# Attention followed by a mixture of experts on one core: the last attention pass reordered, the first norm's shift moved into the last norm's bias

## The chip, the cores and the metric

One Trainium2 chip, one core of it. The metric is the device time of one execution in microseconds, the median of several runs.

## What is computed

For x of 2 x 1024 tokens and 256 channels the kernel computes, in fp32 accuracy,

```
x = x + layernorm(attention(layernorm(x)))
x = x + layernorm(moe(layernorm(x)))
attention: q = h Wq (32 heads of 64), k = h Wk, v = h Wv (8 groups), rotary on q and k,
  scores = 30 tanh((q k + alibi) / 8 / 30), causal softmax, context Wo + bo
moe: router softmax over 8 experts, the two best, weights renormalised;
  sum over experts of weight * down(silu(gate) * up) (176 hidden each)
  + sigmoid(h w) * down(silu(gate) * up) (704 hidden, shared)
layernorm(x) = (x - mean) / sqrt(var + 1e-5)
```

## The kernel before

Every fp32 product is made of three fp32r products, high by high, high by low and low by high (`three`, L455), so each operand is split into a high part (a cast) and a low part (a subtraction). All tensors that matter stay in SBUF; `yacc` holds the attention output (16 blocks of 128 tokens by 256), `X2` the input x again and then the sum of x and the normalised attention output, `XTh` and `XTl` the transposed normalised x in two parts.

**The attention pass.** A pass n = 2g + b is one group of heads g and one batch b; sixteen of them run, the inner ones in a hardware loop. A pass has two head pairs p, a pair has ten units v (`unit_pieces`, L54), so a pass has twenty units u. For each unit TensorE makes the scores (`scores`, L561) in one of two halves of PSUM banks 0 to 3, ScalarE applies tanh (`capped`, L876) and exp (`exponential`, L901), GpSimd masks the diagonal units (L1045) and sums some of them (L1054), VectorE sums the last three units of each pair (`diagonal_sums`, L1296), and TensorE multiplies by the values (`context`, L578). ScalarE's queue is: tanh of unit u+1, at some u a copy of the context to `CX` (L899), exp of unit u, and extras. tanh of unit u waits until the buffer of unit u - 5 has been summed (L881), so tanh of unit 12 waits for L1303 of unit 7. TensorE's loop (L673) issues for two units at a time: the scores three and four units ahead, row sums (`row_sums`, L601, four matmuls with ones), the context of both units, and a side step (`side`, L639). The row sums become reciprocals (`inverse_sums`, L1255) and scale the context (`normalise`, L1278, for the second half of the tokens, `normalise_in_psum`, L1267, for the first), which is split and projected (`project_out`, L616, 24 matmuls into banks 6 and 7, called SD or FY), and VectorE adds the result to `yacc` (`add_out`, L1317; semaphore `y_added`).

**The last pass (n = 15).** It has no next pass to prepare. Batch 0 is complete when the projection of pass 14, second half, is added, and this pass takes in its norms and its router. TensorE's side steps (L639 to L671): at unit 4 the projection of pass 14, second half; at p = 1, v = 5 and 6 the four transpose steps of batch 0's new x (two steps at each, and each step four 128x128 transposes, `transpose_x`, L464); at v = 7 and 8 the router's two halves (`router`, L480, six matmuls of 512 columns each); at v = 9 the router's logits turned by tokens (L490), the last row sums, and the projection of pass 15, first half. After the loop (L783 to L789): gate and up products of the first two hidden tiles (`first_gate_up`, L744, 12 matmuls each) and the projection of pass 15, second half.
VectorE in this pass (L1411 to L1460 with `early`): with p = 0 it adds the projection, takes the statistics of eight blocks (`attention_stats`, L1327), normalises the context, computes the norm's factors (`ln_factors`, L1150: 1/std with one Newton step, and `nbias` = -mean/std), normalises eight blocks of `yacc` in place (L1334), adds them to x (`new_x`, L1347, one instruction of 2048 elements) and only then makes the diagonal sums (L1303 to L1313). With p = 1 it takes the statistics of the new x, later the factors, and writes eight normalised blocks (`new_x_norm`, L1357). ScalarE computes the square roots (`roots`, L798) after the exp of units 8 and 15; each loads a table ahead and another behind. GpSimd clears `CT` and splits the first two tiles of the expert weights after unit 15 (L1114 to L1118), ahead of the sums of unit 16 and the mask of unit 17.

**The feed-forward part.** Four chunks of 512 tokens, 17 hidden tiles j of 128 each. Per tile TensorE makes gate and up (12 matmuls), the expert's weight per token (`gates`, L713, one matmul), and down (L720, 12 matmuls) of tile j - 2; ScalarE silu (L960) and the high part (L969); VectorE two products (L1491, L1493) and the low part (L1499). gate_up(j) waits for the products of tile j - 2. The first chunk also carries everything for batch 1: statistics, norm, new x, its norm, transposes, router, two best (`first_chunk`, L748 and L1503). The later chunks run in a hardware loop, and each carries the output norm of the chunk before (L1533 to L1539): `ln_factors`, then ScalarE's Identity with scale `rstd` and bias `nbias` (`normalised`, L803), then the sum with `X2` (`residual`, L1542).

The orders are written out by hand; semaphores tie the queues.

## Time and profile before

| | us |
|---|---|
| median of 3 runs (1271.06 to 1281.5) | 1273.74 |
| the profiled execution's own time | 1273.54 |
| its span, first to last instruction | 1271.8 |
| TensorE busy (matmuls) | 1204.5 (95%) |
| VectorE busy | 849.5 (67%) |
| ScalarE busy | 762.4 (60%) |
| GpSimd busy | 599.7 (47%) |

All times of the trace are counted from the start of the span. PE is TensorE, PEld its weight loads, DVE VectorE, ACT ScalarE, POOL GpSimd, SP SyncE. A fp32 matmul of the context or of the row sums stands as two instructions. An instruction's row gives its start, its duration, its line, what it writes and reads, and in brackets the idle time of its engine before it with what ended it. In the slices a digit is the busy share in tenths; PEclk is the clock that TensorE was granted, in tenths of full speed.

### The profile page before, as it was taken

How to read it: one execution, taken by the hardware profiler on the slowest of the kernel's cores; microseconds unless marked ns; L12 is line 12 of the kernel's file. 1: busy time of each engine (PE TensorE's matmuls, PEld its weight loads, DVE VectorE, ACT ScalarE, POOL GpSimd, SP SyncE). 2: the span in 40 equal slices, each digit the busy share in tenths (PEclk: the TensorE clock that was granted, in tenths of full speed). 3: DMA queues.
4: the chain of work that ended last, by engine and by line, in shares of the span. 5: the costliest groups of instructions: out<-in, count | busy, mean ns of one | idle time of the engine just before them, and what ended most of it. 6: DMA issues, size and time to landing. Idle time of an engine off the chain costs nothing.

```text
span 1271.8 us, 20873 instructions
## 1 busy us (share of the span) xinstructions
PE 1204.5 (95%) x6448; PEld 837.6 (66%) x6448; DVE 849.5 (67%) x1347; ACT 762.4 (60%) x976; POOL 599.7 (47%) x646
## 2 busy tenths in 40 slices
PE   5989999999999999999999999999588999999996
PEld 4764566666656666666666665656257878888886
DVE  7747668577586775766757768576769565554554
ACT  4466676676776767767667677677625444342433
POOL 2456655675756756676576575676603410000000
PEclk9998999999999999999999999999799999999998
DMA  4594442523524326234252351424012200000000
GB/s 161 223 284 121 93 100 55 130 51 91 125 47 109 70 71 141 49 91 89 55 138 49 91 116 47 110 61 107 1 63 71 87 1 18 1 16 0 0 16 17
DMA packets 56519, 100.68 MB, mean 79 GB/s; under 512 B 25449, under 2 KB 31977, under 8 KB 56073
## 3 DMA queue, kind: packets, MB, share of 16 engines
q1 hardware_dynamic: 56475, 100.14, 30.9%
q8 instruction: 23, 0.38, 0.1%
q14 instruction: 21, 0.17, 0.0%
HBM read 34.89 MB, written 14.81 MB: 39 GB/s over the span
## 4 chain that ended last, share of the span: by engine, by line
PE 79%; DVE 8%; issue 3%; ACT 3%; SPq 2%; POOL 2%; DMA 2%; ACTq 0%; POOLq 0%; DVEq 0%
PE PS L459 28%; PE PS L596 18%; PE PS L574 11%; PE PS L575 10%; PE PS L730 7%; PE PS L612 5%; DVE stats L1143 1%; SPq L368 1%; PE PS L717 1%; ACT PR L885 1%; ACT PR L905 1%; DVE yacc L1334 1%; POOL PR L1045 1%; DMA X<-in_x 1%; DVE XTl L1171 1%
## 5 line engine op out<-in xcount | busy, mean ns | idle before, releaser
L885 ACT ACTIVATE PR<-PS 128x1024 f32<-128x1024 f32 (+1 forms) x320 | 300.6, 939 | 249.9 <-PE PS L575 231.9
L905 ACT ACTIVATE PR<-PR 128x1024 f32<-128x1024 f32 (+1 forms) x320 | 312.9, 978 | 0.0
L596 PE MATMUL PS<-PR,VS 128*64 128x512 f32 (+3 forms) x1536 | 284.5, 498 | 5.9 <-POOL PR L1045 5.9
L574 PE MATMUL PS<-QSa,KKa 128*128 128x512 f32 (+3 forms) x768 | 269.5, 362 | 7.0 <-ACT PR L885 5.4
L575 PE MATMUL PS<-QSb,KKb 68*128 68x512 f32 (+3 forms) x768 | 256.3, 350 | 0.0
L1045 POOL TENSOR_SCALAR_AFFINE_SELECT PR<-PR 128x256 f32<-128x256 f32 x256 | 119.1, 479 | 199.7 <-ACT PR L905 199.7
L574 PEld LDWEIGHTS PS<-QSa,KKa 128*128 128x128 f32 x768 | 147.1, 192 | 85.7 <-ACT PR L885 43.3
L596 PEld LDWEIGHTS PS<-PR,VS 128*64 128x64 f32 x1536 | 99.6, 138 | 157.2 <-issue 130.6
L459 PE MATMUL PS<-XTh,WF 128*128 (+1 forms) x528 | 179.6, 401 | 2.2 <-DVE yacc L1493 1.9
L1054 POOL TENSOR_TENSOR sumf<-sumf,PR 128x512 f32<-128x512 f32 x128 | 160.8, 1285 | 9.6 <-ACT PR L905 9.6
L575 PEld LDWEIGHTS PS<-QSb,KKb 68*128 68x128 f32 x768 | 147.4, 192 | 14.3
L459 PEld LDWEIGHTS PS<-XTh,WF 128*128 128x128 f32 x528 | 100.3, 190 | 25.5 <-issue 2.9
L1054 POOL TENSOR_TENSOR sumf<-PR 128x512 f32<-128x512 f32 x64 | 81.3, 1290 | 75.7 <-ACT PR L905 75.7
L969 ACT CAST Hh<-yacc 128x512 fp32r<-128x512 f32 (+1 forms) x68 | 42.4, 623 | 113.1 <-DVE yacc L1493 113.1
L459 PE MATMUL PS<-XTl,WF 128*128 (+1 forms) x264 | 105.3, 399 | 0.0
L730 PE MATMUL PS<-WF,Hh 128*128 128x256 f32 (+1 forms) x544 | 102.2, 286 | 1.9 <-DVE Hl L1499 1.7
L1491 DVE TENSOR_TENSOR yacc<-PS,yacc 128x512 f32<-128x512 f32 (+1 forms) x68 | 46.9, 690 | 85.2 <-ACT yacc L960 85.0
L1324 DVE TENSOR_TENSOR yacc<-PS,yacc 128x1024 f32<-128x1024 f32 x29 | 35.5, 1225 | 96.2 <-PE PS L459 96.2
L730 PEld LDWEIGHTS PS<-WF,Hh 128*128 128x128 f32 (+1 forms) x544 | 89.3, 193 | 9.9 <-issue 3.5
L1261 DVE STREAM_TRANSPOSE EO<-PS 128x512 f32<-128x512 f32 x64 | 45.9, 717 | 72.1 <-PE PS L612 72.0
L960 ACT ACTIVATE yacc<-PS 128x512 f32<-128x512 f32 (+1 forms) x68 | 40.6, 596 | 74.2 <-PE PS L717 50.8
L730 PE MATMUL PS<-WF,Hl 128*128 128x256 f32 (+1 forms) x272 | 77.4, 285 | 0.0
(146 smaller groups left out, 2093.6 us busy)
## 6 DMA issues: line engine op xcount, KB each, us to landing
QSa<-ST SPq DMA_DIRECT2D x256, 128.0 KB, 2.4
QSb<-ST SPq DMA_DIRECT2D x128, 128.0 KB, 2.5
KKa<-ks_scratch SPq DMA_DIRECT2D x64, 128.0 KB
WFr<-in_wf SPq DMA_DIRECT2D x17, 384.0 KB, 3.0
ks_scratch<-ST SPq DMA_DIRECT2D x6, 1024.0 KB, 4.3
v_scratch<-V SPq DMA_DIRECT2D x2, 2048.0 KB, 8.0
KKb<-ks_scratch SPq DMA_DIRECT2D x32, 128.0 KB
VS<-v_scratch SPq DMA_DIRECT2D x16, 256.0 KB, 3.4
```

The lines of the kernel that those rows point to most:

```text
L459: mm = pe.matmul(dst, a, b, start=first and i == 0, stop=last and i == len(terms) - 1, **kw)
L574: pe.matmul(dst, KKa[b][:, keys], QSa[:, 2 * p + hh, q], start=True, stop=False)
L575: mm = pe.matmul(dst, KKb[b][0:68, keys], QSb[0:68, 2 * p + hh, q], start=False, stop=True)
L596: mm = pe.matmul(CTX[s0 // CH][DH * hh:DH * (hh + 1), s0 % CH:s0 % CH + w], VS[b][:, t, :], PR[:, u % NP, col:col + w], start=v in CHUNK_S ...
L612: mm = pe.matmul(SUM[c][DH * hh:DH * (hh + 1), :], ones[:], acc[:, hh, :], start=True, stop=True, skip_group_check=True)
L730: mm = pe.matmul(dst, a[units(j), j % NH, tok], w_[units(j), j, w], start=j == 0 and i == 0 and t % 2 == 0, stop=j == NT - 1 and i == 2, s ...
L885: act.activation(PR[:, u % NP, 0:w], SC[:, u % 2, 0:w], ACT.Tanh, scale=1.0 / (CAP * DH ** 0.5)).then_inc(tanh_done, 1)
L905: act.activation(PR[:, u % NP, 0:w], PR[:, u % NP, 0:w], ACT.Exp, scale=CAP).then_inc(exp_done, 1)
L1045: done = pool.affine_select(out=spot, in_=spot, compare_op=ALU.is_ge, fill=0.0, base=0, pattern=[[0, 2], [1, P]], channel_multiplier=-1)
L1054: pool.tensor_tensor(out, a, b, ALU.add).then_inc(pool_summed, 1)
L1261: own.add(dve.transpose(TS, SUM[c]))
L1491: own.add(dve.tensor_tensor(h, up, sg[units(j), j % 2, :], ALU.mult))
```

## The change

The first norm of the new x is no longer written out. With a = yacc, r = 1/std and s = -mean/std, `X2` becomes x + a r (one instruction per block, `scalar_tensor_tensor`), without s. Since s is one number per token, the norm of the new x does not see it; it is kept in a new tensor `shift` and added to the bias of the output norm, per chunk, by one addition over four columns. The second norm of the new x moves from VectorE to ScalarE (`new_x_normalised`, four Identity activations for half a batch), after the exp of units 17 and 19. The projection of pass 14's second half goes from unit 4 to unit 2. The statistics of the attention output are taken in two halves, the first ahead of that projection's addition. On TensorE the first two transpose steps go to v = 7; at v = 9, once all tanh are done, follow the first router half in bank 2, the other two transpose steps in banks 0 and 1, the row sums, the projection, and the second router half in bank 4. Turning the logits goes behind the first gate-up. The gates are turned for each half apart, the second half behind the second tile's gates, and VectorE reads it after the products of tile 1. Batch 1's norms in the first chunk change in the same way.

TensorE and ScalarE:

```diff
@@ router
-                split = NB // 2 + HB // 2 * (b + 1)
+                split = NB // 2 + (HB // 2 * (b + 1) if b > 0 else TPC // 2 * (c + 1))
@@ side
-                if (p, v) == ((1, 2) if more else (0, 4)) and not (first and b == 0):
+                if (p, v) == ((1, 2) if more else (0, 2)) and not (first and b == 0):
                     project_out(n - 1, 1, 1 + (1 - b), ropes)
-                if hoisted:
-                    if v in (5, 6):
-                        i = 2 * v - 10
-                        pe.wait_ge(y_added, J - 2)
-                        transpose_new_x(0, i, SD[:, 0, :], NB // 2 + i - 1)
-                        transpose_new_x(0, i + 1, SD[:, 1, :], NB // 2 + i)
-                    if v in (7, 8):
-                        router(0, v - 7, SD[:, 8 - v, :])
-                    if v == 9:
-                        router_by_tokens(0, SD[:, 0, :])
+                if hoisted and v == 7:
+                    pe.wait_ge(y_added, J - 2)
+                    for i in range(2):
+                        transpose_new_x(0, i, SD[:, i, :], NB // 2 + i - 1)
+                if hoisted and v == 9:
+                    pe.wait_ge(tanh_done, NU * B * G)
+                    router(0, 0, PS[:, 2, :])
+                    for i in range(2, 4):
+                        transpose_new_x(0, i, PS[:, i - 2, :], NB // 2 + i - 1)
                 if v == 9 and not more:
                     row_sums(n, p, 1)
...
-                    project_out(n, 0, 0, ropes, (1, 0) if hoisted else (0, 1))
+                    project_out(n, 0, 0, ropes)
+                if hoisted and v == 9:
+                    router(0, 1, CTX[0])
@@ first_chunk, TensorE
                         if j == 0:
-                            pe.wait_ge(y_added, J)
-                            for c in range(2):
-                                transpose_gates(0, c, SD[:, c, :])
-                            pe.wait_ge(cbT_read, 2)
+                            transpose_gates(0, 0, spare)
+                            pe.wait_ge(cbT_read, 1)
...
                         gates(0, j, FIRST_GATE_BANK[j])
+                        if j == 1:
+                            pe.wait_ge(y_added, J)
+                            transpose_gates(0, 1, SD[:, 1, :])
+                    if j == 2:
+                        pe.wait_ge(cbT_read, 2)
@@ after the passes
-            pe.wait_ge(tanh_done, NU * B * G)
             first_gate_up(0)
+            router_by_tokens(0, PS[:, 2, :])
             pe.wait_ge(split_done, M)
             pe.wait_ge(ctx_read, M)
+            pe.wait_ge(lg_read, 1)
             first_gate_up(1)
@@ ScalarE
+            def new_x_normalised(b, half):
+                t0 = HB * b + TPC * half
+                normalised(NX + 2 * b + 1, t0, lambda t: X2[:, t0 + t, :], lambda t: yacc[:, t0 + t, :], xn_ready)
...
-                            if u in (18, 19):
+                            if u == 17:
+                                new_x_normalised(0, 0)
+                            if u == 18:
                                 for i in range(2):
-                                    transposed(NB // 2 + 2 * (u - 18) + i, SD[:, i, :])
+                                    transposed(NB // 2 + i, SD[:, i, :])
+                            if u == 19:
+                                new_x_normalised(0, 1)
...
-            router_products(0, 0, SD[:, 1, :])
-            router_products(0, 1, SD[:, 0, :])
             context_copied(B * G, -1)
+            for i in range(2, 4):
+                transposed(NB // 2 + i, PS[:, i - 2, :])
+            router_products(0, 0, PS[:, 2, :])
+            router_products(0, 1, CTX[0])
...
-                if not started and j == 5:
+                if not started and j == 4:
                     roots(NX + 3, HB, HB)
...
+                        if j in (5, 6):
+                            new_x_normalised(1, j - 5)
```

VectorE (`attention_blocks`, `variances` and `new_x_stats` hold the statistics of before, cut apart):

```diff
@@ ln_factors
+                done = dve.scalar_tensor_tensor(out=into[:, c], in0=mv[:, c, 0], scalar=-1.0, in1=rstd[:, c],
+                                                op0=ALU.mult, op1=ALU.mult)
+                if moved is not None:
+                    own.add(done)
+                    own.wait()
+                    done = dve.tensor_tensor(into[:, c], into[:, c], moved, ALU.add)
+                done.then_inc(ln_ready, 1)
...
+            def attention_factors(b):
+                ln_factors(NX + 2 * b, HB * b, HB, into=shift)
+
+            def new_x(b, half):
+
+                dve.wait_ge(x2_in[b], 16)
+                dve.wait_ge(ln_ready, NX + 2 * b + 1)
+                for t in range(HB * b + TPC * half, HB * b + TPC * (half + 1)):
+                    own.add(dve.scalar_tensor_tensor(out=X2[:, t, :], in0=yacc[:, t, :], scalar=rstd[:, t:t + 1],
+                                                     in1=X2[:, t, :], op0=ALU.mult, op1=ALU.add))
...
+            def last_pass(n, b):
+
+                m = 4 * n
+                attention_blocks(0, 0)
+                inverse_sums(m - 1, 1)
+                normalise(n - 1, 1, 1 - b)
+                add_out(n - 1, 1 - b, 1)
+                attention_blocks(0, 1)
+                variances(0)
+                inverse_sums(m, 0)
+                normalise_in_psum(n, 0)
+                for k in range(3):
+                    diagonal_sums(n, 0, k)
+                attention_factors(0)
+                inverse_sums(m + 1, 1)
+                normalise(n, 0, b)
+                for half in range(2):
+                    new_x(0, half)
+                new_x_stats(0)
+                inverse_sums(m + 2, 0)
+                new_x_factors(0)
+                normalise_in_psum(n, 1)
+                diagonal_sums(n, 1, 0)
+                for i in range(2):
+                    transposed(NB // 2 + i, SD[:, i, :])
+                for k in (1, 2):
+                    diagonal_sums(n, 1, k)
...
             body(G - 1, last=True)
+            for i in range(2, 4):
+                transposed(NB // 2 + i, PS[:, i - 2, :])
             inverse_sums(M - 1, 1)
-            two_best(0)
             normalise(B * G - 1, 1, B - 1)
             add_out(B * G - 1, 1, 0)
+            router_read(0, PS[:, 2, :])
+            two_best(0)
             weigh(0)
             add_out(B * G - 1, 1, 1)
-            for c in range(2):
-                gates_read(0, c, SD[:, c, :])
+            gates_read(0, 0, PS[:, 5, :])
@@ first_chunk, VectorE
                     hidden(j, j, FIRST_GATE_BANK[j], False)
+                    if j == 1:
+                        gates_read(0, 1, SD[:, 1, :])
                     if j == 0:
-                        attention_stats(1)
+                        for half in range(2):
+                            attention_blocks(1, half)
+                        variances(1)
+                    if j == 1:
+                        attention_factors(1)
                     if j in (1, 2):
-                        attention_norm(1, j - 1)
+                        new_x(1, j - 1)
                     if j == 3:
-                        new_x(1)
+                        new_x_stats(1)
                     if j == 4:
-                        new_x_stats(1)
-                    if j in (5, 6):
-                        new_x_norm(1, j - 5)
+                        new_x_factors(1)
...
@@ chunk, VectorE
                     if j == 3:
-                        ln_factors(2 * NX + q - 1, 0, TPC)
+                        ln_factors(2 * NX + q - 1, 0, TPC, moved=shift[:, bass.ds(TPC * (q - 1), TPC)])
```

## Rows read from the trace of the kernel before

**Rows 1.** The page, part 2: the span in 40 equal slices
```profile
PE   5989999999999999999999999999588999999996
...
PEclk9998999999999999999999999999799999999998
```

**Rows 2.** Windows: busy us of each engine, PEclk, DMA share, GB/s
```profile
913.80:940.10 26.30, 15.67 (x88) 10.57 (x89) 20.41 (x46) 9.97 (x16) 9.29 (x9) 0.87 0.21 70
...
955.10:990.00 34.90, 30.89 (x148) 25.50 (x149) 34.05 (x84) 18.69 (x27) 13.40 (x7) 0.89 0.22 68
...
1046.50:1120.50 74.00, 74.00 (x416) 63.91 (x415) 38.80 (x68) 26.22 (x42) 0.00 (x0) 1.00 0.02 8
```

**Rows 3.** Waits, 862 to 955 us: us in total, times, longest
```profile
PE PS L612 <- DVE sumf L1313: 5.4, 1, 5.4
```

**Rows 4.** Timeline of ScalarE (start us, us, instruction, idle before it)
```profile
886.07 0.21 ACT L801 ACTIVATE std<-vareps 128x8 f32<-128x8 f32 x1 [1.56 <-DVE vareps L1148]
...
887.59 1.03 ACT L885 ACTIVATE PR<-PS 128x1024 f32<-128x1024 f32 x1
...
895.75 0.60 ACT L885 ACTIVATE PR<-PS 128x512 f32<-128x512 f32 x1 [4.75 <-DVE sumf L1303]
...
901.97 1.03 ACT L885 ACTIVATE PR<-PS 128x1024 f32<-128x1024 f32 x1 [2.31 <-PE PS L575]
```

**Rows 5.** Timeline of VectorE, 872 to 924 us
```profile
872.34 0.69 DVE L1294 TENSOR_TENSOR CTl<-CX,CTh 128x512 fp32r<-128x512 f32 x1
...
881.18 1.22 DVE L1324 TENSOR_TENSOR yacc<-PS,yacc 128x1024 f32<-128x1024 f32 x1 [3.01 <-PE PS L459]
882.44 2.71 DVE L1143 BATCH_NORM_STATS2 stats<-yacc 128x6 f32<-128x256 f32 x8
...
889.24 2.86 DVE L1334 TENSOR_SCALAR yacc<-yacc,rstd,nbias 128x256 f32<-128x256 f32 x8
892.21 2.29 DVE L1351 TENSOR_TENSOR X<-X,yacc 128x2048 f32<-128x2048 f32 x1
894.42 1.22 DVE L1303 TENSOR_TENSOR sumf<-PR,sumf 128x1024 f32<-128x1024 f32 x1
...
919.07 4.61 DVE L1334 TENSOR_SCALAR yacc<-X,rstd,nbias 128x256 f32<-128x256 f32 x8
```

**Rows 6.** Timeline of TensorE, 898 to 956 us
```profile
898.01 1.98 PE L612 MATMUL PS<-sumf,ones 128*64 128x512 f32 x4 [5.35 <-DVE sumf L1313]
...
921.76 1.94 PE L474 MATMUL PS<-idn,yacc 128*128 128x128 f32 x8 [7.99 <-issue]
...
924.48 2.49 PE L596 MATMUL PS<-PR,VS 128*64 128x512 f32 x8
...
936.14 1.08 PE L612 MATMUL PS<-sumf,ones 128*64 128x512 f32 x4
...
955.16 0.77 PE L459 MATMUL PS<-XTh,WF 128*128 128x512 f32 x1 [1.93 <-DVE yacc L1493]
```

**Rows 7.** Timeline of GpSimd, 915 to 922 us
```profile
915.45 3.57 POOL L1020 TENSOR_TENSOR WF<-WFr,WF 128x768 fp32r<-128x768 f32 x2
...
921.46 0.46 POOL L1045 TENSOR_SCALAR_AFFINE_SELECT PR<-PR 128x256 f32<-128x256 f32 x1
```

**Rows 8.** Chain that ended last: start us, us, what
```profile
878.07 3.09 PE PS L459 x24
...
1046.55 2.81 PE PS L459 x12
```

**Rows 9.** Timeline, an earlier norm on ScalarE
```profile
20.01 2.08 ACT L808 ACTIVATE X<-X,nbias,rstd 128x256 f32<-128x256 f32 x4 [4.42 <-DVE nbias L1164]
```

**Rows 10.** Timeline of VectorE, 972 us
```profile
972.14 2.34 DVE L1499 TENSOR_TENSOR Hl<-yacc,Hh 128x512 fp32r<-128x512 f32 x1
```

**Rows 11.** Timeline of TensorE, 987 us
```profile
987.32 0.80 PE L717 MATMUL PS<-CT,SL 128*128 128x512 f32 x1 [2.79 <-DVE yacc L1493]
```

**Rows 12.** Timeline of VectorE, the last norm
```profile
1266.18 0.16 DVE L1164 SCALAR_TENSOR_TENSOR nbias<-mv,rstd 128x4 f32<-128x4 f32 x1
```

90 lines of the change are left out of this document (30 added, 60 removed).

## The prediction

> **What bounds the kernel now.** I read the slices of the page first: TensorE is busy nine tenths nearly everywhere, and the one dip inside the program lies in slices 29 and 30, some 890 to 950 us, where its granted clock falls too [rows 1]. So TensorE sets the time, and the change, which touches one attention pass and the first feed-forward chunk, can only win what TensorE loses there. The windows give the size: from 913.8 to 940.1 it is busy 15.7 of 26.3 us, from 955.1 to 990 it is busy 30.9 of 34.9 us at a clock of 0.89 while VectorE is busy 34.05 of 34.9, and in the later chunks it is busy 74.0 of 74.0 [rows 2]. The waits name the last of the masked row sums, L1313 on VectorE, as what TensorE waits 5.4 us for [rows 3], and its timeline shows 7.99 us of idle time ahead of the transposes of the new x [rows 6]. The timelines then give the order in which things are late. Four places count.
>
> (a) ScalarE reaches the square root of the first norm before the variances are there (1.56 us idle) and its next tanh starts at 887.59; the tanh after next-but-one waits 4.75 us for VectorE's L1303, and the tanh at 901.97 waits 2.31 us for TensorE, which was itself held by the row sums [rows 4, 6]. VectorE is late because it does the projection's addition only at 881.18, then statistics (2.71), eight normalised blocks (2.86) and the addition of x (2.29), all ahead of L1303 at 894.42 [rows 5].
> (b) The second norm takes VectorE 4.61 us from 919.07, and the transposes at 921.76 wait for it [rows 5, 6].
> (c) The tail: last row sums at 936.14, first matmul that needs the first hidden tile at 955.16, 19.0 us later [rows 6].
> (d) The first chunk after 955 is bound by VectorE [rows 2], with one wait of 2.79 us at 987.32 for the hidden tile behind the norm of the other batch [rows 11].
>
> **Part 1, the first half of the last pass.** The output projection of the pair before moves from step 4 to step 2. It is the same 24 matmuls (3.09 us [rows 8]); it now starts at about 873.1, where its operand is ready (L1294 from 872.34 for 0.69 [rows 5]), and ends at 876.2 instead of 881.16. VectorE adds it at 876.3, 4.9 us earlier than the 881.18 of [rows 5], and four of the eight statistics were done before that, so the variances are ready at about 879.7. ScalarE comes to the root at 883.3 and waits for nothing: 1.56 us gone. Between the root and L1303 stands only the context's normalisation (three instructions, 2.1 us): no eight blocks (2.86), no addition of 2048 elements (2.29). L1303 then runs at about 883.7 and not 894.42, so ScalarE's 4.75 us wait goes whole, and the last of the masked sums is ready at some 888.8, where TensorE reaches the row sums at 889.1; so the 5.35 us of TensorE [rows 6] go and with them ScalarE's later 2.31 us. ScalarE's own chain is what is left: 1.56 + 4.75 + 2.31 = **8.6 us** earlier at the tanh of 901.97. TensorE does not set it: three microseconds more of projection ahead of scores 7 and 8 only use ScalarE's idle time of the step after.
> Bounds: if ScalarE has to wait 2.3 us for scores that TensorE runs at half clock, 6.3; if the clock stays up and TensorE is never late, 9.5. I take 8.6, the sum of the rows.
>
> The products of the first norm are cheaper: eight instructions that multiply by 1/std and add x in one, instead of eight and one large. No row has this form; eight of the tensor-scalar kind at the same 256 elements took 2.86, and one addition over 2048 elements 2.29 [rows 5]; I take 2.7, bounds 2.3 and 4.6 (the eight blocks when GpSimd was writing). They start when the row sums' normalisation is over, at about 894, and their statistics are ready at 900; ScalarE wants them at 902.3, so they are hidden with 2 us to spare.
>
> **Part 2, up to the last row sums.** From the tanh of 901.97 to the mask at 921.46 to 921.92 everything is a chain of ScalarE and GpSimd (GpSimd clears CT and splits two expert tiles, 3.57 us, ahead of the last full sums [rows 7]), and none of it is edited: the mask ends at 913.3, and TensorE idles ahead of it some 5 us that are not won. In the kernel before the last row sums start 14.2 us after the mask (936.14 [rows 6]), since the transposes and a second pair, the routers and the tokens follow each other. Now the chain is: the context of unit 17, half of the 2.49 us of [rows 6], 1.3; eight transposes 1.7 net of their 1.94; ScalarE's cast 0.6 and the last exp 0.6, since the exp stands behind both casts on ScalarE's queue; the mask 0.5 [rows 7]; the last context 0.6; one router half, six of the matmuls whose twelve take 2.81 [rows 8], 1.5; the second transposes at full clock 1.2. That is 8.0, and 0.1 for hand-overs: 8.1 instead of 14.2, **6.1 us**. The second half of the norm, four instructions on ScalarE at 2.08 us for four [rows 9], ends 2.1 us after the last exp, when the router half is just over; the context copy behind it costs the row sums nothing. Bounds: 3.5 if TensorE stays at half clock through router and transposes (2.6 more), 7.
>
> The Trainium skill (ScalarE: Activation LUTs, Rules for kernel authors) wants additions and multiplications on VectorE and not on ScalarE. The trace agrees for the bare instruction, 2.08 us for four against 2.86 for eight [rows 5, 9]. By the rule part 2 would lose some 0.7 us per half. Here VectorE is the late engine, so the sum above does without the rule.
>
> **Part 3, from the last row sums to the second gate-up's successor.** Before: 19.0 us. Now on TensorE: row sums 0.9, projection 3.0, the second router half 1.4, gate-up 2.8, tokens 0.6, a wait of 0.4 for VectorE's copy of the logits, gate-up 2.8, projection 3.0, together 14.9. Then nothing is beside it: addition 1.2 (as [rows 5]) and 0.1, copy of the first gates 0.7, gates 0.3, silu 0.6, two products 1.4, hand-overs 0.2: 4.5. Sum 19.4, a loss of **0.4**. The transposition of the other gates goes behind the second gates and is hidden here. Bounds: gain 1, loss 3 (gates and transposes at the low clock).
>
> **Part 4, the first chunk.** VectorE sheds eight blocks (2.9), the addition (2.3) and eight more blocks (2.9) and takes on eight of the new kind (2.7) and one copy of gates (0.7): 4.7 us less. ScalarE takes twice 2.08 us in steps 5 and 6, where TensorE gives each step 4.4 us (74.0 over 17 [rows 2]) and the hidden tile needs 2.1 of it. So TensorE becomes the bound. What it loses now in 955 to 990 is 4.0 us idle and, at a mean clock of 0.89, at most 0.22 of the stretch at half rate, 3.8 us [rows 2]: 7.8 in all. What stays: the slow start after the idle tail, 1.5, and a new wait: the first down projection now waits for the copy of the second gates, which stands behind the statistics (2.71 and 0.8), the low part 0.7, two products 1.4 and itself 0.7 on VectorE, some 2.0 us more on TensorE. 7.8 - 3.5 = **4.3 us**; bounds 0 and 7.8.
>
> **Part 5.** Each later norm gets one addition over four columns: 0.2 with its hand-over, as L1164 [rows 12]. Three stand beside TensorE, the last on the path: loss **0.2**. The new statistics halves, the semaphores and the changed register offsets I cost at nothing; VectorE's slack hides them. No DMA is added; the load of x's second half waits for the last scores, which come 17 us earlier, and is wanted 35 us later.
>
> **Sum.** 8.6 + 6.1 - 0.4 + 4.3 - 0.2 = 18.4 us from the profiled execution's 1273.54: 1255.1. That execution and the median, 1273.74, agree within 0.2, so I predict **1255**.
>
> **Rivals.** *The tail is not shortened*: the last exp, behind two casts on ScalarE, makes mask, context, router and second transposes late, and what part 2 saves comes back as idle time (TensorE's 5 us ahead of the mask speak for it, the clock is low there). Then 1255.1 + 6.1 = 1261.2. Against: each link is priced by a row. Chance 0.20.
> *The first chunk gives nothing*: the new wait of the down projection and the low clock after it eat part 4: 1259.4. For it: 0.89 of clock in [rows 2]; against: the 2.79 us wait of [rows 11] hangs on work that is gone. 0.12.
> *GpSimd holds up the new products.* L1499, with two SBUF inputs, took 2.34 us when L1020 ran beside it [rows 10] and takes 0.69 elsewhere, 1.65 more. The new products also read two, beside GpSimd's sums; with three such hold-ups (5 us) and 2 us of slack the root comes 3 us late: 1258.1. 0.06.
> The Trainium skill (SBUF — State Buffer, the section on the two sides of the ports) says that such an instruction and one of GpSimd that reads SBUF lock each other out for a whole instruction; by that rule, the trace agrees.
> *Slower*: the clock. After the 5 us of idle time before the mask TensorE falls from 2.4 to 1.2 GHz, as at 921.76 (1.94 us for eight transposes). If the short waits of the new tail keep it there until the third step of the chunk, 19.5 us of its work in parts 2 and 3 and 9 us of part 4 take twice as long: 1255.1 + 28.5 = 1283.6. It decides from 19 us of full-rate work lost. Against: after the 7.99 us wait the kernel before was back at full rate by the router. 0.04.
>
> **Range and chances.** Forecast 0.58, with 1251 to 1259.5 as its own range. 1250 to 1266 leaves out the clock case, a tail that loses more than all of part 2, and a first chunk with no loss at all. One per cent, about what a measurement of this kernel can tell, is 12.7 us: 1261.0. Faster by more: 0.58, of the tail case 0.06, of the chunk case 0.10, of the port case 0.05, in all 0.79; within 1%: 0.17; slower: 0.04.
>
> **What would show it.** Right: no wait for L1313, and the tanh of 901.97 at about 893; the last row sums at about 921; the third gate-up at about 941; VectorE no longer full in the 35 us after that. Wrong: a wait of TensorE for the root's successor in the first half, more than 10 us from mask 17 to the last row sums, or a chunk whose steps stay at 5 us. A time above 1262 means that part 1 or part 2 failed.

## The result and the profile after

| | before | after |
|---|---|---|
| median, us | 1272.43 (four runs) | 1258.65 (four runs) |
| range, us | 1271.06 to 1281.5 | 1256.93 to 1260.13 |
| span of the profiled execution, us | 1271.8 | 1258.4 |

The ratio is 0.9876, 95% interval 0.9828 to 0.9925: 1.2% faster. The time lies in the stated range and in the forecast's own (1251 to 1259.5), 3.7 us above the predicted 1255. But it also lies where the second rival put it (1259.4), and that rival describes in part what happened in the first feed-forward chunk: part 4 of the sum gave nothing. Without part 4 the sum is 1259.4, 0.1 us inside the forecast's own range, so the time alone does not tell the forecast from this rival.

The slices of the page, the rows that answer to [rows 1]:

```profile
PE   5998999999999999999999999999788999999996
...
PEclk9998999999999999999999999999999999999998
```

The digits of TensorE in the dip rise from 5, 8, 8 to 7, 8, 8, and the granted clock no longer shows a slice at 7. The span can be cut at events that both kernels have. The cuts are the last row sums of the pass before (R), the last row sums of the last pass (S), the gates of tile 0 (G0) and of tile 11 (G11) of the first chunk, the gates of tile 0 of the second chunk (C1), and the end:

| stretch, us | before | after |
|---|---|---|
| start to R | 866.80 | 866.60 |
| R to S, the last pass | 69.34 | 54.86 |
| S to G0, the tail | 16.28 | 17.26 |
| G0 to G11, tiles 0 to 10 of the first chunk | 56.03 | 55.30 |
| G11 to C1 | 32.85 | 33.84 |
| C1 to the end | 230.50 | 230.54 |

So the whole gain is in the last pass, 14.5 us; the tail takes 1.0 back, and the first chunk, where 4.3 were forecast, gives nothing (88.88 against 89.14 from G0 to C1). Of these 89.14 the stretch from G11 to C1 holds 1.0 us of low clock that comes and goes between profiles (see the clock, below).

ScalarE in the last pass, where [rows 4] stood (start us, us, instruction, idle before it):

```profile
884.37 0.21 ACT L805 ACTIVATE std<-vareps 128x8 f32<-128x8 f32 x1
...
885.89 1.02 ACT L889 ACTIVATE PR<-PS 128x1024 f32<-128x1024 f32 x1
...
889.18 0.60 ACT L889 ACTIVATE PR<-PS 128x512 f32<-128x512 f32 x1
...
892.99 1.00 ACT L889 ACTIVATE PR<-PS 128x1024 f32<-128x1024 f32 x1
...
903.88 0.21 ACT L805 ACTIVATE std<-vareps 128x8 f32<-128x8 f32 x1 [0.57 <-DVE vareps L1360]
```

The root at 884.37 waits for nothing, the tanh at 885.89 is the one of 887.59 before, the tanh at 889.18 has lost its 4.75 us wait for VectorE, and the tanh at 892.99 is the one of 901.97: 9.0 us earlier (8.8 counted from R, against 8.6 forecast).

VectorE, where [rows 5] stood:

```profile
876.06 1.22 DVE L1345 TENSOR_TENSOR yacc<-PS,yacc 128x1024 f32<-128x1024 f32 x1 [3.23 <-PE PS L460]
...
884.13 1.22 DVE L1324 TENSOR_TENSOR sumf<-PR,sumf 128x1024 f32<-128x1024 f32 x1
...
895.46 4.76 DVE L1370 SCALAR_TENSOR_TENSOR X<-yacc,rstd,X 128x256 f32<-128x256 f32 x8
...
908.63 1.73 DVE L1180 SCALAR_TENSOR_TENSOR nbias<-mv,rstd 128x8 f32<-128x8 f32 x1
```

The projection is added at 876.06 and not 881.18, and the first masked sum runs at 884.13 and not 894.42. The new instruction, which multiplies and adds x, takes 4.76 us for eight, not 2.7: GpSimd's sums run at the same time, from 895.07 (the first row below), and the first three of the eight take 2.78 us. Its statistics so end at 903.85, and the second root above waits 0.57 us for them.

GpSimd beside the new instructions; TensorE and GpSimd, where [rows 6] and [rows 7] stood:

```profile
895.07 2.49 POOL L1070 TENSOR_TENSOR sum<-sum,PR 128x256 f32<-128x256 f32 x2
```

```profile
890.39 1.08 PE L613 MATMUL PS<-sumf,ones 128*64 128x512 f32 x4 [1.24 <-ACT CX L903]
...
913.21 1.97 PE L597 MATMUL PS<-PR,VS 128*64 128x512 f32 x4 [4.70 <-POOL PR L1061]
...
921.46 1.08 PE L613 MATMUL PS<-sumf,ones 128*64 128x512 f32 x4
...
941.44 0.48 PE L460 MATMUL PS<-XTh,WF 128*128 128x512 f32 x1 [1.56 <-DVE yacc L1526]
```

```profile
906.75 3.59 POOL L1036 TENSOR_TENSOR WF<-WFr,WF 128x768 fp32r<-128x768 f32 x2
910.29 2.50 POOL L1070 TENSOR_TENSOR sumf<-sumf,PR 128x512 f32<-128x512 f32 x2
912.74 0.42 POOL L1061 TENSOR_SCALAR_AFFINE_SELECT PR<-PR 128x256 f32<-128x256 f32 x1
```

The mask of unit 17 starts at 912.74 (forecast: it ends at 913.3), the last row sums at 921.46 (921), the third gate-up at 941.44 (941). TensorE's idle time ahead of unit 17's context is there too, 4.70 us (5).

### The profile page after: what moved, and what is told of

Read it like the earlier page. It is cut to its first block, busy times and chain, and to the rows that moved or that the text cites. A ratio compares the mean times of both kernels' runs of the same rounds, so it can differ in the third digit from the quotient of the medians.

```text
span 1258.4 us, 20883 instructions
## 1 busy us (share of the span) xinstructions
PE 1196.9 (95%) x6448; PEld 836.1 (66%) x6448; DVE 834.5 (66%) x1333; ACT 768.7 (61%) x992; POOL 601.1 (48%) x646
## 4 chain that ended last, share of the span: by engine, by line
PE 83%; DVE 5%; ACT 4%; issue 3%; POOL 3%; DMA 1%; SPq 1%; ACTq 0%; POOLq 0%; DVEq 0%
PE PS L460 31%; PE PS L597 18%; PE PS L575 11%; PE PS L576 10%; PE PS L730 7%; PE PS L613 5%; ACT PR L913 1%; POOL sumf L1070 1%; ACT PR L889 1%; PE PS L717 1%; DVE yacc L1524 1%; POOL PR L1061 1%; DMA X<-in_x 1%; SPq L369 1%; DVE yacc L1526 1%
## 5 line engine op out<-in xcount | busy, mean ns | idle before, releaser
L597 PE MATMUL PS<-PR,VS 128*64 128x512 f32 (+3 forms) x1536 | 283.3, 495 | 10.9 <-POOL PR L1061 10.7
L983 ACT CAST Hh<-yacc 128x512 fp32r<-128x512 f32 (+1 forms) x68 | 42.2, 620 | 111.4 <-DVE yacc L1526 111.4
L974 ACT ACTIVATE yacc<-PS 128x512 f32<-128x512 f32 (+1 forms) x68 | 40.5, 596 | 69.9 <-PE PS L717 45.7
L1070 POOL TENSOR_TENSOR sum<-sum,PR 128x256 f32<-128x256 f32 x64 | 70.8, 1106 | 15.0 <-POOL PR L1061 9.4
```

The lines of the kernel that those rows point to most:

```text
L597: mm = pe.matmul(CTX[s0 // CH][DH * hh:DH * (hh + 1), s0 % CH:s0 % CH + w], VS[b][:, t, :], PR[:, u % NP, col:col + w], start=v in CHUNK_S ...
L1070: pool.tensor_tensor(out, a, b, ALU.add).then_inc(pool_summed, 1)
```

## The experiments

Every run was timed over five rounds against the kernel before on its own chip. The medians of before in the three groups are 1273.93, 1273.94 and 1273.87 us, so ratios may be set side by side. One execution's time up to R, which no edit touches, varies from 861.5 to 867.1 us among the profiles, as much as most effects here; so a verdict rests on the stretches first and on the ratio second.

| run | median us | ratio (95%) | R to S | S to G0 | G0 to G11 | G11 to C1 |
|---|---|---|---|---|---|---|
| a1 changed kernel again | 1259.78 | 0.9888 (0.9866 to 0.9910) | 54.94 | 17.27 | 55.38 | 33.84 |
| a2 gates together | 1260.89 | 0.9892 (0.9871 to 0.9914) | 54.91 | 18.71 | 55.01 | 32.80 |
| a3 chunk's norm on VectorE | 1254.48 | 0.9842 (0.9817 to 0.9866) | 55.57 | 17.27 | 51.84 | 32.81 |
| a4 GpSimd's work later | 1255.13 | 0.9847 (0.9821 to 0.9873) | 53.55 | 17.26 | 54.42 | 32.82 |
| b1 projection at unit 4 | 1259.99 | 0.9891 (0.9876 to 0.9906) | 58.67 | 17.26 | 55.38 | 32.81 |
| b2 pass's norm on VectorE | 1256.00 | 0.9869 (0.9848 to 0.9889) | 56.96 | 17.26 | 54.41 | 32.82 |
| b3 norm over four tiles | 1254.85 | 0.9854 (0.9836 to 0.9872) | 54.91 | 17.26 | 53.40 | 32.80 |
| b4 statistics a tile later | 1256.86 | 0.9869 (0.9853 to 0.9884) | 54.90 | 17.28 | 53.80 | 32.80 |
| c1 norm ahead of the wait | 1255.40 | 0.9855 (0.9840 to 0.9870) | 55.01 | 17.26 | 52.18 | 33.86 |
| c2 a4 and a3 | 1251.30 | 0.9826 (0.9812 to 0.9840) | 52.63 | 17.26 | 51.85 | 32.80 |
| c3 a4 and c1 | 1252.64 | 0.9833 (0.9820 to 0.9847) | 52.57 | 17.26 | 52.20 | 32.84 |
| c4 c3 and statistics later | 1251.14 | 0.9825 (0.9809 to 0.9841) | 52.57 | 17.26 | 51.21 | 33.81 |

**a1, the changed kernel again.**

> The changed kernel unedited, as the reference for the other runs of this chip. Both theories: 13 to 15 us faster than the kernel before; the first down projection of the first chunk waits 2.6 us for the copy of the second gates, and the gates of tile 7 wait 1.8 us. If the clock alone (1.0 us lost between tile 11 and the end of the first chunk at 0.94) is chance, it changes here.

It is 1.1% faster than before, 14 us. The gates of tile 7 wait 2.2 us. The wait of the down projection does not show here, since gate-up 2 ran at the low clock (0.50 from 939.49 to 944.75) and took its place. G11 to C1 is 33.84 us again, 1.0 more than in the kernel before and in most variants.

**The clock.** The last column and some of the others differ by 1 to 2 us between runs that no edit sets apart there. Windows, first of a4 and then of a1, some 4 us from the same point of the work on (row sums and the next scores of the last pass; columns as in [rows 2], the granted clock is the first of the last three):

```profile
888.90:893.00 4.10, 4.08 (x9) 2.11 (x10) 1.96 (x4) 2.78 (x3) 2.96 (x4) 0.50 0.00 0
```

```profile
888.30:892.50 4.20, 4.17 (x18) 2.15 (x20) 2.92 (x5) 4.20 (x5) 2.96 (x4) 1.00 0.00 0
```

Some 3.5 us ahead of it both were idle for 1.37 us at the same place. The one has a granted clock of 0.50, that is 1.2 GHz, and does 9 matmuls in it, the other 1.00, 2.4 GHz, and does 18. a4 and b2 lose 1.8 us in R to S by this, and the changed kernel, a1, c1 and c4 lose 1.0 in G11 to C1. A difference of that size in one stretch of one profile tells nothing by itself.

The clock also falls in the step from the gates of tile 7 to those of tile 8, behind TensorE's wait at tile 7. The same step, in the kernel before, the changed kernel, a4 and a3:

```profile
987.32:993.73 6.41, 6.41 (x30) 5.77 (x30) 4.51 (x9) 3.67 (x6) 3.29 (x2) 0.75 0.20 61
```

```profile
972.78:979.36 6.58, 6.58 (x30) 5.77 (x31) 2.24 (x4) 5.10 (x10) 1.83 (x1) 0.74 0.27 69
```

```profile
969.75:975.06 5.31, 5.16 (x30) 4.23 (x30) 2.08 (x3) 3.83 (x8) 1.86 (x1) 1.00 0.29 74
```

```profile
970.71:975.71 5.00, 5.00 (x30) 4.42 (x31) 3.79 (x8) 3.52 (x6) 2.45 (x2) 1.00 0.28 90
```

The waits ahead of it were 2.79, 1.77, 2.18 and 0.21 us. In the changed kernel, a1, a2 and b1 the clock is 0.74 and the step takes 6.5 to 6.6 us; in a4 and b2, after the same wait of 2.18 us, it is 1.00 and the step takes 5.3; in all runs that shorten the wait to 1.53 us or less it is 1.00. a4 and b2 have no edit in the chunk, and their 54.4 us from G0 to G11 are what the changed chunk takes when the clock stays up; the others take 55.0 to 55.4. So 1.0 us of a gain that is counted from a1's 55.38 is clock.

**a2, gates together.**

```diff
-                            transpose_gates(0, 0, spare)
-                            pe.wait_ge(cbT_read, 1)
+                            pe.wait_ge(y_added, J)
+                            for c in range(2):
+                                transpose_gates(0, c, SD[:, c, :])
+                            pe.wait_ge(cbT_read, 2)
...
-            gates_read(0, 0, PS[:, 5, :])
+            for c in range(2):
+                gates_read(0, c, SD[:, c, :])
```

> Undoes one part: both halves of the gates are turned and copied ahead of tile 0, as before the change. Theory 1 (the missing 4 us of the first chunk went into the first down projection, which waits for the copy of the second gates behind the statistics): the wait of 2.65 us goes, gates 2 to gates 3 take 5 and not 8.7 us, the third gate-up starts 1 to 1.5 us later, and the run is 2 to 3 us faster than the changed kernel. Theory 2 (the chunk is bound by VectorE's queue, and the wait only shows it): the low part of tile 0 comes as late as before, and the run is within 1 us of the changed kernel.

The second theory holds. G0 comes 1.44 us later, the gates of tile 3 follow 0.9 sooner (12.07 us after G0 against 12.97), and the gates of tile 7 again wait 2.2 us. From R to C1 both take 161.43 us, but 1.0 of a1's is the low clock behind tile 11; up to G11 a2 takes 1.0 us more, and the ratios are alike. So gates together gain nothing: the wait that the split brought costs no more than the split saves.

**a3, the first chunk's second norm on VectorE.**

```diff
-                        if j in (5, 6):
-                            new_x_normalised(1, j - 5)
...
                         new_x_factors(1)
+                    if j in (5, 6):
+                        blocks_normalised(1, j - 5)
```

`blocks_normalised` is four `tensor_scalar` instructions for half a batch: a block times `rstd`, plus `nbias`.

> Undoes one part: in the first chunk the second norm of batch 1 is back on VectorE (eight instructions behind the products of tiles 5 and 6). Theory 1 (two times 2.07 us on ScalarE in tiles 5 and 6 hold up its silu, so that the gates of tile 7 wait 1.8 us): VectorE now has 1.4 us more in each of the two tiles and ScalarE 2.1 less; the gates of tile 7 wait 1 us or less and the run is 0.5 to 1.5 us faster. Theory 2 (the move took a load from the late engine): VectorE is late again, the wait grows to the 2.8 us of the kernel before, and the run is 1 us or more slower.

The first theory holds, and the effect is larger than it said: G0 to G11 falls from 55.38 to 51.84 us, the wait at tile 7 from 2.17 to 0.21, and the run is 5 us faster at the median. Of the 3.5 us in the stretch 2.0 are the wait and the rest mostly the step behind it, 5.00 us and not 6.57; against a4 and b2, where the clock did not fall there, the gain is 2.6. The reading is in ScalarE's timeline of the changed kernel, tile 5:

```profile
965.39 0.60 ACT L974 ACTIVATE yacc<-PS 128x512 f32<-128x512 f32 x1
967.47 0.62 ACT L983 CAST Hh<-yacc 128x512 fp32r<-128x512 f32 x1 [1.48 <-DVE yacc L1526]
967.99 2.07 ACT L812 ACTIVATE yacc<-X,nbias,rstd 128x256 f32<-128x256 f32 x4
969.97 0.82 ACT L817 CAST WF<-WFr 128x768 fp32r<-128x768 f32 x1
970.70 0.58 ACT L974 ACTIVATE yacc<-PS 128x512 f32<-128x512 f32 x1
```

From silu (L974, 965.39) to silu (970.70) it is 5.31 us, with nothing idle but the wait for VectorE's products ahead of L983. TensorE gives a tile 4.45. In a3 the same stretch is

```profile
965.27 0.60 ACT L974 ACTIVATE yacc<-PS 128x512 f32<-128x512 f32 x1
967.36 0.62 ACT L983 CAST Hh<-yacc 128x512 fp32r<-128x512 f32 x1 [1.49 <-DVE yacc L1530]
...
968.62 0.59 ACT L974 ACTIVATE yacc<-PS 128x512 f32<-128x512 f32 x1
```

from silu to silu 3.35 us.

**b3, the norm spread over four tiles.** ScalarE's eight instructions stand in tiles 5 to 8, two in each.

```diff
-                        if j in (5, 6):
-                            new_x_normalised(1, j - 5)
+                        if 5 <= j < 9:
+                            act.wait_ge(ln_ready, NX + 4)
+                            for c in range(HB + 2 * (j - 5), HB + 2 * (j - 5) + 2):
+                                act.activation(yacc[:, c, :], X2[:, c, :], ACT.Identity, bias=nbias[:, c:c + 1],
+                                               scale=rstd[:, c:c + 1]).then_inc(xn_ready, 1)
```

> Changes one thing: ScalarE's second norm of batch 1 is spread over tiles 5 to 8, two blocks each, and not four in tiles 5 and 6. Theory 1 (2.07 us in one tile is what makes silu late): 1.04 us a tile leaves silu where TensorE needs it, the wait of 1.8 us at the gates of tile 7 goes, and the run is 1 to 2 us faster than the changed kernel. Theory 2 (the wait at tile 7 is of its bank, which is read by the product of tile 6, whatever ScalarE does): it stays above 1 us and the run is the same.

G0 to G11 is 53.40 us, 2.0 less than in a1 and 1.0 less than in a4 and b2; the wait at tile 7 is 1.19, not gone. The first theory has the sign, but not the whole wait: 1.04 us a tile still makes the loop 4.3 us, with no slack to catch up what came before. (That these are the two table loads of the root in tile 4, 1.28 us each, is an argument from ScalarE's rows; no run moved them alone.)

**c1, the norm ahead of ScalarE's wait.** The norm stays on ScalarE, in the same tiles.

```diff
+                if not started and j in (5, 6):
+                    new_x_normalised(1, j - 5)
                 act.wait_ge(hid_done, n + 1)
...
-                        if j in (5, 6):
-                            new_x_normalised(1, j - 5)
```

> Changes one thing: in tiles 5 and 6 ScalarE's four norm instructions stand behind the silu, ahead of its wait for VectorE's products, and no longer behind the high part. Theory (ScalarE's queue is a loop through silu 0.6, products 1.4, high part 0.6, norm 2.07, weights 0.8: 5.3 us a tile against TensorE's 4.45): the norm now lies in the 1.48 us in which ScalarE waits for VectorE, the loop falls to 4.1 to 4.4 us, the gates of tile 7 wait 1 us or less, gates 0 to gates 11 take 52 to 53.5 and not 55.3 us, and the run is 2 to 4 us faster than the changed kernel, with the norm still on ScalarE. Rival (the norm itself is too slow there, wherever it stands in the tile): the high part is 0.6 us later, the wait stays at 2 us, no gain.

The theory holds. G0 to G11 falls to 52.18 us, within 0.4 of a3, the gates of tile 7 wait 0.58 us, and the run is 4 us faster than a1 at the median. ScalarE's timeline in tile 5:

```profile
964.70 0.60 ACT L974 ACTIVATE yacc<-PS 128x512 f32<-128x512 f32 x1
965.20 2.07 ACT L812 ACTIVATE yacc<-X,nbias,rstd 128x256 f32<-128x256 f32 x4
967.17 0.61 ACT L985 CAST Hh<-yacc 128x512 fp32r<-128x512 f32 x1
...
968.42 0.59 ACT L974 ACTIVATE yacc<-PS 128x512 f32<-128x512 f32 x1
```

The four norm instructions now fill the time in which VectorE makes the products; silu to silu is 3.72 us. So it is not ScalarE's slower instruction that cost the gain but its place in the queue.

**b1, the projection at unit 4 again.**

```diff
-                if (p, v) == ((1, 2) if more else (0, 2)) and not (first and b == 0):
+                if (p, v) == ((1, 2) if more else (0, 4)) and not (first and b == 0):
```

> Undoes one part: the projection of the pass before stands at unit 4 again and not at unit 2; VectorE's order stays. Theory (8.6 us of the gain come from VectorE's chain of addition, statistics, root, sums, and the earlier projection is what lets the root start without a wait): VectorE adds at 881 again, the root waits 1.5 us, L1324's sums come 5 us later, and the run is 4 to 6 us slower than the changed kernel. Rival (the gain lies in the work taken off VectorE, and the place of the projection is worth little): 0 to 1.5 us slower, the root's own wait alone.

VectorE's addition comes 4.9 us later after R and the last pass takes 3.7 us more. Two rows, of VectorE and of TensorE:

```profile
877.83 1.23 DVE L1345 TENSOR_TENSOR yacc<-PS,yacc 128x1024 f32<-128x1024 f32 x1 [8.15 <-PE PS L460]
```

```profile
888.93 1.98 PE L613 MATMUL PS<-sumf,ones 128*64 128x512 f32 x4 [1.89 <-DVE sumf L1334]
```

The addition, 14.38 us after R against 9.46; and the row sums, which wait 1.89 us for VectorE's last masked sum. But the root waits only 0.26 us, not 1.5, and the ratio of the whole, 0.9891 against 0.9888, shows no difference, where the intervals leave room for some 3 us either way. By the stretch the projection's place is worth up to 3.7 us, the clock of that profile included; by the time of the whole it isn't shown. The clock is 0.50 there from 888.93 to 893.50, as in a4, where it cost 1.8 us; by that estimate some 1.9 are the projection's. In either case most of the 14.5 us does not come from it: with the projection at unit 4 the last pass still takes 10.7 us less than before.

**b2, the last pass's second norm on VectorE.** The same eight instructions as in a3, ahead of the context's normalisation of the second pair; ScalarE's are gone.

```diff
-                            if u == 17:
-                                new_x_normalised(0, 0)
...
-                            if u == 19:
-                                new_x_normalised(0, 1)
...
                 new_x_factors(0)
+                for half in range(2):
+                    blocks_normalised(0, half)
```

> Undoes one part: in the last pass the second norm of batch 0 is back on VectorE, eight instructions ahead of the context's normalisation. Theory (the mask of unit 17, late by GpSimd's own work, covers about 3 us of VectorE, and the eight blocks with 2.7 us end at about 913): VectorE's first diagonal sum comes at 915.6 and not 913.2, ScalarE has 4.1 us less, and as the transposes wait for ScalarE's casts and not for VectorE the run is within 1.5 us of the changed kernel. Rival (VectorE is the late engine throughout the tail): 3 us or more slower.

VectorE's timeline, and GpSimd's:

```profile
906.73 4.77 DVE L1381 TENSOR_SCALAR yacc<-X,rstd,nbias 128x256 f32<-128x256 f32 x8
...
913.48 1.22 DVE L1320 TENSOR_TENSOR sumf<-PR,sumf 128x1024 f32<-128x1024 f32 x1
```

```profile
906.63 2.53 POOL L1066 TENSOR_TENSOR sumf<-sumf,PR 128x512 f32<-128x512 f32 x2
```

The blocks take 4.77 us beside GpSimd's last full sums and the masks behind them, end at 911.5, and the masked sum is at 913.48, 51.96 us after R against 46.6 in the changed kernel. Yet from the third row sums of the pass to S it is 19.88 us against 19.62 in a1; the rest of the 2.0 us in R to S lies ahead of that, with the low clock. So the move of this norm to ScalarE, the change's second named part, is worth 0.3 us in the last pass. The ratio, 0.9869 against 0.9888, has overlapping intervals and shows no loss either.

**a4, GpSimd's clearing and splits later.**

```diff
-                            if u == PU + 5:
+                            if u == NU - 1:
                                 pool.wait_ge(sel_ready, 1)
                                 pool.memset(CT[:].bitcast(F32), 0.0).then_inc(ct_zero, 1)
                                 expert_weights_low(0)
                                 expert_weights_low(1)
```

> Changes one thing: GpSimd clears CT and splits the first two expert tiles after its last mask and not ahead of the last full sums. Theory (TensorE's 4.7 us of idle time ahead of unit 17's context is this 5.4 us of GpSimd): the mask of unit 17 ends at about 910.3 instead of 913.2, VectorE's factors of the second norm are no longer held up (2 us instead of 4.9), and the run is 2.5 to 4 us faster. Rival: the mask comes earlier but the last exp behind ScalarE's casts and norm takes its place, and less than 1 us is won.

GpSimd, then one row of VectorE and one of TensorE:

```profile
907.13 2.50 POOL L1070 TENSOR_TENSOR sumf<-sumf,PR 128x512 f32<-128x512 f32 x2 [2.40 <-ACT PR L913]
909.58 0.41 POOL L1061 TENSOR_SCALAR_AFFINE_SELECT PR<-PR 128x256 f32<-128x256 f32 x1
...
915.22 1.81 POOL L1132 MEMSET CT<- 128x2048 f32 x1
```

```profile
906.11 0.17 DVE L1180 SCALAR_TENSOR_TENSOR nbias<-mv,rstd 128x8 f32<-128x8 f32 x1
```

```profile
910.05 1.70 PE L597 MATMUL PS<-PR,VS 128*64 128x512 f32 x4 [1.87 <-POOL PR L1061]
```

The mask of unit 17 starts at 909.58, 44.75 us after R against 46.1 in spite of the 1.8 us of low clock ahead of it. The last of VectorE's six small factor instructions takes 0.17 us where it took 1.73 at 908.63, and TensorE waits 1.87 us and not 4.70. In c2, c3 and c4, where the clock does not fall there, R to S is 52.6 us, 2.3 to 2.4 less than in a1. The theory holds, by the stretch just under the size it gave (2.5 to 4 us).

**b4, batch 1's statistics one tile later.**

```diff
...
+                    if j == 0:
+                        gates_read(0, 1, SD[:, 1, :])
                     if j == 1:
-                        gates_read(0, 1, SD[:, 1, :])
-                    if j == 0:
                         for half in range(2):
                             attention_blocks(1, half)
                         variances(1)
-                    if j == 1:
+                    if j == 2:
                         attention_factors(1)
-                    if j in (1, 2):
-                        new_x(1, j - 1)
+                    if j in (2, 3):
+                        new_x(1, j - 2)
...
```

ScalarE's roots follow a tile later, and its norm goes to tiles 6 and 7.

> Changes one thing: batch 1's statistics stand one tile later (tile 1), with its factors and blocks behind them in tiles 2 and 3, and the copy of the second gates stands in tile 0; ScalarE's norm goes to tiles 6 and 7. Theory 1 (the first down projection waits for the gates' copy behind 3.5 us of statistics): its wait of 2.65 us falls below 0.5, the clock does not fall, and the run is 3 to 4 us faster than the changed kernel. Theory 2 (VectorE's queue bounds the chunk): the same statistics hold up tile 2 instead, and the run is within 1 us.

One of TensorE's waits in the chunk:

```profile
978.71 0.63 PE L475 MATMUL PS<-idn,yacc 128*128 128x128 f32 x4 [1.99 <-DVE XTl L1192]
```

The wait at tile 7 is 0.98 us, and another of 1.99 us stands at the transposes of tile 8. That these are held by the norm, now in tiles 6 and 7, is argued and not shown apart. Whether the down projection's wait of 2.65 us is gone can't be seen here, as it didn't show in a1 either; in c4, at full clock, it is gone. G0 to G11 is 1.6 us less than in a1 and 0.6 less than in a4 and b2, and the median 2.9 less, just under the first theory's 3 to 4. The run moved two things at once, the statistics and ScalarE's norm, and doesn't part them.

**c2, c3, c4, edits put together.** They have no diff of their own.

> Puts two single edits together: GpSimd's clearing and splits after its last mask, and batch 1's second norm on VectorE. They touch different stretches (before the last row sums, and tiles 5 to 7). If both causes are separate the stretches add up: 1.4 us less from first to last row sums of the last pass, 3.5 less from gates 0 to gates 11; about 5 to 8 us faster than the changed kernel, 1251 to 1254. If they are one gain counted twice: about 1255.

> GpSimd's clearing and splits after its last mask, and ScalarE's norm of batch 1 ahead of its wait for the products. If the loop on ScalarE is the cause, as good as with the norm on VectorE, 1251 to 1254; if ScalarE's instruction itself is the cost, 1255 or more.

> The run before, and in addition batch 1's statistics one tile later, with the norm in tiles 6 and 7. If the first down projection's wait is a loss of its own, 1 us or more faster than without it; if VectorE's queue only moves the wait to a later tile (the transposes of tile 8 wait 2 us, as they did with the statistics moved alone), the same within 1 us or slower.

c2 has both stretches, 52.63 and 51.85 us: the gains are separate and add up. c3 has 52.57 and 52.20 with the norm still on ScalarE. Windows of the first chunk, of a3 and of c3, G0 to G11:

```profile
938.56:990.40 51.84, 46.88 (x259) 39.37 (x260) 41.02 (x100) 28.74 (x44) 22.71 (x12) 1.00 0.27 84
```

```profile
934.49:986.69 52.20, 46.89 (x259) 39.38 (x260) 38.54 (x92) 32.33 (x52) 22.01 (x12) 1.00 0.28 84
```

Both have TensorE at full clock throughout, and from G11 to C1 too. c4 gains another 1.0 us in G0 to G11 and 0.0008 of ratio, inside the interval. Its first down projection does not wait any more, but the third waits 1.70 us and the gates of tile 7 wait 1.53 where c3's waited 0.58. So the wait is for the most part moved to later tiles; that it gains 1 us for the whole is not shown. All three beat both kernels; c2, with 0.9826 against 0.9888 of the changed kernel, has an interval that ends below that one's. For which of the three is best the intervals are too wide.

## Why the prediction was right, and where it was not

*Part 1, 8.6 us earlier up to the tanh of 901.97.* Right by its three terms: 9.0, of which 0.2 was there at R. The three waits are gone from the rows. Wrong in two of the things beside it. The eight new products take 4.76 us and not 2.7, above the bound of 4.6: in the first chunk, where little of GpSimd runs beside them, four take 1.66 to 1.68, so the bare price is 3.3, and the other 1.4 are put down to GpSimd, whose sums run beside the slow three; no run moved those sums. With 2 us of slack this cost the 0.57 us wait of the root. This is the third rival, in small. And the projection's earlier place, which I took as what releases the root, is not what carries the gain: without it (b1) 10.7 of 14.5 us remain.

*Part 2, 6.1 us.* Right: from mask 17 (921.46, then 912.74) to the row sums (936.14, then 921.46) it is 14.68 and 8.72 us, 6.0 less. The first rival (tail not shortened) is out. The rule of the Trainium skill (ScalarE: Activation LUTs, Rules for kernel authors), additions and multiplications on VectorE, would have part 2 lose by the norm on ScalarE; b2 shows that the norm's engine matters 0.3 us here. In the first chunk the rule's choice (a3) is the faster one, but c1 shows that 3.2 of its 3.5 us come with the norm still on ScalarE.

*Part 3, a loss of 0.4.* 19.02 before, 19.98 after: a loss of 1.0, in its bounds.

*Part 4, 4.3 us.* This step failed: from the third gate-up to the second chunk's first gates it is 86.14 before and 86.42 after. I wrote that ScalarE takes twice 2.08 us "where TensorE gives each step 4.4 us and the hidden tile needs 2.1 of it", which counts ScalarE's load and the hidden tile's chain side by side. On ScalarE's queue they stand one behind another, since it waits for VectorE's products in the middle: silu 0.6, wait 1.48, high part 0.6, norm 2.0, weights 0.7, 5.31 us from silu to silu. This loop stands in tiles 5 and 6. The wait at the gates of tile 7 is this:

```profile
972.78 0.50 PE L717 MATMUL PS<-CT,SL 128*128 128x512 f32 x1 [1.77 <-DVE yacc L1526]
```

1.77 us, after 2.79 before [rows 11]. a3 and c1 take the norm out of the loop in two ways, and both give 3.2 to 3.5 us in G0 to G11: with a3, at a full clock, G0 to C1 is 84.65 us against 88.88 before, 4.2 us, the size of the forecast's term, though with the norm on VectorE. VectorE did shed its load, 45.39 us busy from G0 to G11 before and 38.49 after (the third engine column), but in tiles 5 and 6 ScalarE took over as the bound. The term was made of 4.0 us idle and 3.8 us at half rate, less 3.5 us of new losses, and neither of the two was won. TensorE's idle time from G0 to G11 is 5.88 us before and 5.98 after. The granted clock of the two stretches below is 0.91 and 1.00 before and 0.94 and 0.95 after; worked out from these, an estimate, some 5 us of full-rate work are lost to it both times. In a3 and c2 it is 1.00 and 1.00. Windows G0 to G11 and G11 to C1, of the kernel before and then of the changed one:

```profile
952.42:1008.45 56.03, 50.15 (x256) 41.93 (x256) 45.39 (x100) 28.51 (x43) 21.37 (x11) 0.91 0.25 78
1008.45:1041.30 32.85, 30.54 (x180) 26.28 (x179) 19.34 (x73) 13.38 (x20) 7.30 (x4) 1.00 0.08 25
```

```profile
938.72:994.02 55.30, 49.32 (x260) 42.15 (x260) 38.49 (x92) 32.55 (x52) 21.94 (x12) 0.94 0.26 79
994.02:1027.86 33.84, 31.81 (x180) 27.43 (x179) 19.34 (x73) 13.44 (x20) 7.31 (x4) 0.95 0.08 24
```

The new wait of the first down projection that I allowed 2.0 us is there,

```profile
947.36 0.79 PE L730 MATMUL PS<-WF,Hh 128*128 128x256 f32 x2 [2.65 <-ACT Hh L983]
```

2.65 us, and a2 shows that it costs no more than the split saves at G0.

*Part 5, 0.2.* The additional instruction is there at the last norm,

```profile
1251.60 0.16 DVE L1180 SCALAR_TENSOR_TENSOR nbias<-mv,rstd 128x4 f32<-128x4 f32 x1
1251.79 0.16 DVE L1185 TENSOR_TENSOR nbias<-nbias,shift 128x4 f32<-128x4 f32 x1
```

0.2 us from start to start; C1 to the end, 230.50 and 230.54, shows less than that.

*The sum.* 18.4 forecast, 13.4 found: part 1 and 2 14.7 of 14.7 (0.2 of it ahead of R), part 3 0.6 short, part 4 4.6 short, part 5 0.2 better. That the time stays in the forecast's own range is in part luck, since with part 4 at nothing the sum lies at its edge. The second rival's number, 1259.4, was nearly met, by a mechanism that it named only in half: it had the down projection's wait and the low clock, and not ScalarE's loop. Against a3's 84.65 us the changed kernel's 89.14 are 4.5 more; 2.6 of them are the norm's place, by a4 and b2, and some 1.9 the clock. The slower rival, TensorE's clock down to the third step of the chunk, is out: in the changed kernel the clock is 0.50 at 913.21 and 1.00 from 916.90 on, ahead of the router's matmuls at 918.99.

*What stays open.* The largest gains, VectorE's lighter first norm (part 1) and TensorE's new order of transposes and router (part 2), rest on the rows before and after; no run undid either, and b1 and b2 only rule out the projection's place and the second norm's engine as the cause of most of them. Open too are how much the projection's place is worth (0 by the whole, up to 3.7 by one stretch), and why the granted clock falls after the same 1.37 us, or the same 2.18 us, of idle time in some kernels and not in others.

## What to carry to other kernels

Work moved from a late engine to an idle one has to be priced in that engine's queue order: an engine that waits in the middle of each step for another has a loop time of its own work plus that wait, and only what is placed inside the wait is free. Ask of each move whether the step's loop stays below the bounding engine's; here 2.07 us of norm behind the wait made it 5.3 against 4.45 and cost 2.6 us, 3.5 where TensorE's clock fell after the wait, and the same instructions ahead of the wait cost 0.4 at most. And where a chain of the idle engine ends in a mask or a sum that the next stage needs, housekeeping on it (clearing, splits) belongs behind the last of these: 2.3 us here for one line moved.

## What the runs showed of the hardware

The instruction that multiplies by a per-token factor and adds a second SBUF tensor, 128x256 in fp32, took some 0.41 us each in a row when GpSimd was mostly idle (1.66 to 1.68 us for four); of eight in a row, 4.76 us, the first three took 2.78 us beside two sums of GpSimd. The small factor instructions over eight columns took 0.17 us alone and 1.73 to 1.75 beside GpSimd's splits of 1.8 us each, and 0.17 again when a4 moved those. The Trainium skill (SBUF — State Buffer, on the two sides of the ports) describes such an exclusive hold of the shared pair; the rows agree. The granted clock fell to 0.50 for some 4 us behind an idle time of 1.37 us in a4 and stayed at 1.00 after the same one in a1, worth 1.8 us in one stretch. It was 0.74 in the step behind a wait of 1.77 to 2.18 us in four profiles (6.5 to 6.6 us for the step) and 1.00 behind a wait of 2.18 us in two others (5.3 us).
